# Order of the window stores and loads on SyncE's queue, and the layer 1 weights in seven parts, in a two-layer attention kernel

### What is the reference?

```
AC = jnp.einsum('bhid,bhjd->bhij', q + u_bias[None, :, None, :], k)
BD = jnp.einsum('bhid,hjd->bhij', q + v_bias[None, :, None, :], rp)
BD = _rel_shift(BD)
attn = jax.nn.softmax((AC + BD) * scale, axis=-1)
out = jnp.einsum('bhij,bhjd->bhid', attn, v)
...
# layer 0's gate: a dequantized ffn; layer 1: attention over 4 rows, a gate of 8 experts, 2 chosen
```

### Which lines change?

In each step of the loop SP issues the stores of pair k+3 ahead of the loads of pair k+2. The weights `wb` are no longer loaded in one DMA before the first store but in seven column parts, one each in steps 1 to 7 behind the step's loads; `wi` is issued behind the second pair's stores and the biases behind the third's. GpSimd's casts of `wi` come after the first step's two shifts. TensorE's one wait for `wb` counts the seven parts.

```diff
+B_PARTS = 7
+B_PART = -(-B_COLS // B_PARTS)
...
-            sp.dma_start(wi[:, :], w_int).then_inc(in_int, 16)
-            sp.dma_start(wb[:, :], pack_b).then_inc(in_wb, 16)
-            sp.dma_start(biases[:, :], pack_c).then_inc(in_bias, 16)
...
+            def load_weights(part):
+                columns = slice(part * B_PART, min((part + 1) * B_PART, B_COLS))
+                sp.dma_start(wb[:, columns], pack_b[:, columns]).then_inc(in_wb, 16)
+
             store_pair(0)
             load_pair(0)
             store_pair(1)
+            sp.dma_start(wi[:, :], w_int).then_inc(in_int, 16)
             load_pair(1)
             store_pair(2)
+            sp.dma_start(biases[:, :], pack_c).then_inc(in_bias, 16)
             for k in range(PHASES):
+                if k + AHEAD < PHASES:
+                    store_pair(k + AHEAD)
                 if k + LOAD_AHEAD < PHASES:
                     load_pair(k + LOAD_AHEAD)
-                if k + AHEAD < PHASES:
-                    store_pair(k + AHEAD)
+                if 1 <= k <= B_PARTS:
+                    load_weights(k - 1)
...
-            cast_weights()
-            cast_rest()
             inverse(2)
             normed(2)
...
                 shift(2 * k + 1)
+                if k == 0:
+                    cast_weights()
+                    cast_rest()
...
-                    pe.wait_ge(in_wb, 16)
+                    pe.wait_ge(in_wb, 16 * B_PARTS)
```

### What does the profiler show before the change?

How to read it: one execution, slowest core, us unless ns; L and a number is a source line. 1 busy time by engine, 2 the same in 40 slices (tenths; PEclk the granted TensorE clock), 3 DMA queues, 4 the chain that set the end, 5 groups by cost and what they waited for, 6 DMA issues and landing times.

```text
span 134.1 us, 2593 instructions; the slowest of 8 cores (125.5 to 134.1 us)
## 1 busy us (share of the span) xinstructions
PE 106.7 (80%) x890; PEld 63.3 (47%) x890; DVE 62.7 (47%) x219; ACT 59.1 (44%) x136; POOL 45.4 (34%) x76
## 2 busy tenths in 40 slices
PE   6979997797399964449999598866999955989541
PEld 2334533544268643241667464645477534355121
DVE  0438783740433423250452426356223393659973
ACT  4012992638333844312577535562164261353720
POOL 8118908518514222240223404243031260011550
PEclk9999999999955999955999999995599996586865
DMA  3899944593865754559545592955828500000001
GB/s 76 212 296 261 345 190 122 215 317 98 254 205 175 287 150 189 124 210 320 166 184 123 212 281 65 298 136 224 248 89 289 185 15 5 0 2 0 0 0 39
DMA packets 12639, 22.15 MB, mean 165 GB/s; under 512 B 1233, under 2 KB 3921, under 8 KB 12498
## 3 DMA queue, kind: packets, MB, share of 16 engines
q1 hardware_dynamic: 12338, 21.55, 50.5%
q10 hardware_dynamic: 288, 0.44, 1.5%
HBM read 12.42 MB, written 9.57 MB: 164 GB/s over the span
## 4 chain that ended last, share of the span: by engine, by line
PE 39%; DMA 36%; DVE 11%; issue 4%; SPq 4%; ACT 3%; DVEq 0%; ACTq 0%
DMA windows<-raw_sb 23%; DMA bd<-windows 8%; PE ps L1108 7%; DMA wa<-pack_a 5%; PE ps L1036 5%; PE ps L1126 5%; PE ps L1140 3%; PE ps L1075 3%; PE ps L1200 3%; SPq L294 2%; PE ps L1002 2%; SPq L302 2%; DVE s_sb L773 2%; PE ps L1042 1%; DVE attn L962 1%
## 5 line engine op out<-in xcount | busy, mean ns | idle before, releaser
L773 DVE CUSTOM_DVE_ANT_0 s_sb<-ps,bd 128x512 f32<-128x512 f32 x32 | 22.1, 690 | 48.1 <-DMA bd<-windows 23.1
L412 POOL TENSOR_SCALAR s_sb<-s_sb,s_max 128x512 f32<-128x512 f32 x32 | 22.3, 697 | 58.4 <-DVE s_max L773 57.9
L1126 PE MATMUL ps<-wa,s_sb 128*128 128x128 f32 x128 | 20.4, 308 | 11.1 <-DVE raw_sb L722 10.8
L520 ACT ACTIVATE prob<-ps 128x512 f32<-128x512 f32 x32 | 17.8, 595 | 23.8 <-PE ps L1126 23.8
L1108 PE MATMUL ps<-keys,qu 32*128 32x512 f32 x64 | 20.2, 698 | 4.9 <-DVE s_max L773 3.1
L510 ACT ACTIVATE raw_sb<-ps 128x512 f32<-128x512 f32 x32 | 17.4, 594 | 14.2 <-PE ps L1075 14.2
L1126 PEld LDWEIGHTS ps<-wa,s_sb 128*128 128x128 f32 x128 | 16.1, 157 | 15.5 <-DVE raw_sb L722 14.2
L1075 PE MATMUL ps<-rp,qv 32*128 32x512 f32 x64 | 19.0, 671 | 0.0
L1140 PE MATMUL ps<-prob,v_ext 128*32 128x128 f32 x256 | 11.2, 330 | 1.5 <-DVE o_nat L799 1.5
L1108 PEld LDWEIGHTS ps<-keys,qu 32*128 32x128 f32 x64 | 5.5, 198 | 11.1 <-issue 9.2
L1140 PEld LDWEIGHTS ps<-prob,v_ext 128*32 128x32 f32 x256 | 8.3, 131 | 4.7 <-issue 2.4
(11 more groups left out here) (143 smaller groups left out, 141.4 us busy)
## 6 DMA issues: line engine op xcount, KB each, us to landing
windows<-raw_sb SPq DMA_DIRECT2D x32, 288.0 KB, 4.1
bd<-windows SPq DMA_DIRECT2D x32, 256.0 KB, 3.1
wb<-pack_b SPq DMA_DIRECT2D x1, 1316.0 KB, 10.8
x<-x_all SPq DMA_DIRECT2D x4, 256.0 KB, 8.0
wi<-w_int SPq DMA_DIRECT2D x1, 576.0 KB, 8.4
wave<-waves ACTq DMA_DIRECT2D x1, 288.0 KB, 5.1
wa<-pack_a SPq DMA_DIRECT2D x1, 262.0 KB, 7.1
xo<-x_own SPq DMA_DIRECT2D x1, 192.0 KB, 4.2
```

Source lines behind the costliest of these rows:

```text
L412: pool.tensor_scalar(s_sb[:, u % S_RING, :], s_sb[:, u % S_RING, :], -1.0, s_max[:, u % (2 * S_RING):u % (2 * S_RING) + 1], ALU.mult, ALU. ...
L520: act.activation(prob_t(u), B(TURN[u % 2]).rearrange("p (c q) -> p c q", c=CHUNKS), ACT.Exp, scale=SCALE).then_inc(S["exped"], 1)
L773: dve.tensor_tensor_reduce(s_sb[:, u % S_RING, :], B(SCORE[u % 2]), bd_room(u), -1.0, BIG, ALU.add, ALU.min, s_max[:, u % (2 * S_RING):u % ...
L1126: ins = pe.transpose(B(TURN[u % 2])[:, i * P:(i + 1) * P], s_sb[:, u % S_RING, i * P:(i + 1) * P], ident)
```

### What were the times without the change?

| what | us |
|---|---|
| median of 3 runs (136.79 to 137.53) | 137.03 |
| the profiled execution | 135.94 |
| its span on the slowest core (8 cores: 125.5 to 134.1) | 134.1 |
| PE busy, DVE busy, ACT busy, POOL busy | 106.7, 62.7, 59.1, 45.4 |
| SP waiting at L302 for stores of `raw_sb` to land | 53.1 |

### What did the forecast say?

SP's queue order was taken to bound the loop, each step holding a store's flight. With it lifted, TensorE's 62 us floor plus 12 us allowance gave a 74 us loop, 12 us shorter: 125.5 us, range 119.5 to 131.5.

### Did it help?

New time over old: 0.8993, so faster.

The changed kernel takes 124.22 us (median of 4 runs, 123.12 to 125.65) beside 136.91 us before (4 runs, 136.6 to 137.53); the ratio is 0.8993, with a 95% interval of 0.8916 to 0.9071. The ratio leaves out the two runs after of 125.18 and 125.65 us, in which the cores of one die ran longer than the other's at a lower granted clock; the two medians alone give 0.907. Predicted were 125.5 us, 119.5 to 131.5. In the profiled executions the spans of the eight cores have a mean of 130.4 us before and 118.1 us after.

What follows compares the result with a forecast made beforehand.

Steps and rivals of the forecast that it cites:

- The queue's order sets the step, 5.4 us.: In the loop, SP's queue holds a whole store's flight in each step; sixteen steps make 86.00 us, 5.4 us each.
- two floors, of TensorE and of DMA: Left for the loop after the change: TensorE 62 us at full clock, DMA 59 us including the moved weights.
- The rate of full engines by which the moved weights were priced, 324 GB/s: In the loop, 201 / 0.62 = 324 GB/s, at which 1,316 and 576 KB of weights add 6 us of DMA.
- The loop gets 12 us shorter.: The loop from 22 to 108 us, 86.00 us long, was to take 74 us.
- The allowance of 12 us above the floor: In the loop, an estimated 12 us for imperfect overlap and the first three or four steps of store and load.
- Ahead of the loop nothing waits for the weights.: Before the loop, no wait for weights to remove; the casts, moved behind the first step, are off the path.
- The tail is unchanged.: The part of the kernel after 108 us stays as it was.
- The rival: loads stuck behind younger stores and weights: In SP's queue, loads take 6 us or more, VectorE waits as long as now, 139 us; slower had 0.05.

### Why was the prediction right, and where a step of it was not?

The main cause of the gain, from 136.91 to 124.22 us, is the order of stores and loads in SP's queue. With the order changed alone the kernel took 122.99 us, with the weights moved alone 136.77 us, on a chip where the kernel before took 136.19 us. In the old order the stores of the next pair stood behind loads that wait for the stores of this pair, so a step held one whole flight of a store. With the stores ahead, SP's wait for stores to land fell from 53.1 to 16.7 us on the slowest core, and from 49.5 to 14.1 us in the mean of the cores. Late in the loop a longer flight no longer lengthens the step: stores fly 6.1 us instead of 4.1 us in the median, and four steps take 18.1 us instead of 20.5 us. Early in the loop flights still do: from 36 to 60 us they are 60% of the chain on the slowest core.

- *The queue's order sets the step, 5.4 us.* Right. With the old order and the weights moved, one flight of a store followed the other after 5.3 us as before; with the new order four steps late in the loop took 18.0 us, 4.5 us each.
- *What is left is two floors, of TensorE and of DMA, about 60 us each.* Right in kind and nearly in size. On one core TensorE's work in the loop was 63.64 us at 0.93, 59.2 us at full clock, where 62 us were foreseen, and the DMA engines were busy for 0.81 x 72.9 = 59 us, as foreseen; on the slowest core it was 0.85 x 73.0 = 62 us. From 64 to 84 us TensorE of the slowest core was busy 19.29 of 20 us at a granted clock of 1.00. From 36 to 64 us the DMA engines of the eight cores were busy 0.91 to 0.98. The rate of full engines by which the moved weights were priced, 324 GB/s, was a little too high: that early stretch moved 266 GB/s at 0.98 on the slowest core.
- *The loop gets 12 us shorter.* It got 11.4 us shorter on the core the numbers came from, 11.0 us in the mean of the cores (from 82.2 to 71.2 us between first and last sum). Of the 11.4 us, 6.3 us are idle time of TensorE and 5.1 us its busy time, as the mean granted clock rose from 0.88 to 0.93. The allowance of 12 us above the floor, for imperfect overlap and the slow first steps, stood on no row. The loop took 72.9 - 59.2 = 13.7 us beyond TensorE's work at full clock, 9.3 us of it idle time and 4.4 us of it a clock that did not stay fully up. That the allowance came so near is luck in part.
- *Ahead of the loop nothing waits for the weights.* Wrong, and this is the step that failed: it put their place in the queue at nothing. They were issued without a wait, but they stood in the same queue ahead of the first stores: on one core 5.6 us passed before from the first stores to their loads (14.56 to 20.20 us), and 2.1 us after. The first sum hardly felt it, at 23.1 us before and 22.7 us after in the mean of the cores, but the next ones did: under the new order the fifth sum came at 36.3 us with all weights in front and at 33.5 us with them moved, 2.8 us earlier. The term did not show in the time, because the change took it back, and that the two are of one size is luck. The integer weights, now between the second pair's stores and that pair's loads, delay these loads: 5.05 us passed between the two on one core, and 3.21 us with the integer weights in front again and the rest of the change kept. There the last sum came 2.9 us earlier, at 91.0 instead of 93.9 us, and the kernel took 121.37 us (118.46 to 123.64, beside 123.12 to 125.65 for the change). And the weights that the change moved, which the prediction did price, at 6 us of DMA time, slow the early steps: the 5th to 17th sums took 29.5 us, 27.7 us with the integer weights in front, and 26.4 us with all weights in front. So what the seven parts cost there and what the integer weights cost is not cleanly parted, but together they cost the 3 us that the start had won, and moving the weights gained nothing: the order alone took 122.99 us.
- *The tail is unchanged.* Nearly: from the last sum to the end of the span it was 130.4 - 105.3 = 25.1 us in the mean before and 118.1 - 93.9 = 24.2 us after. On one core the granted clock there was 0.70 before and 0.89 after.
- *The rival: loads stuck behind younger stores and weights fly 6 us or more, and VectorE waits as before.* The flight came nearly true, 5.6 us in the median against 3.1 us, but the wait did not: VectorE's wait for loads halved, from 21.4 to 10.5 us in the mean of the cores, and from 23.1 to 13.7 us on the core the numbers came from.

The 5.6 us from the first stores to their loads behind the weights, and the 2.1 us without, fit a queue whose transfers are worked off in order. The Trainium skill, "DMA: Bandwidth & Descriptors", section "Queues, rings and completion order", states that on each DMA engine the descriptors of one issuing queue are consumed in ring order; this case's traces agree as far as these two times go, 5.6 and 2.1 us, but no run here tells it from a sharing of the engines among all transfers in flight.

### What carries over to other kernels?

In a queue that issues in order, put what can go at once ahead of what has to wait: here one exchange of two lines gave the whole 10%. A transfer that nothing waits for may still delay what stands behind it in the queue, so look at the flight of the first transfer that matters, not only at the waits. When a wait is removed, ask which engines are then full, and whether bulk loads can move to where those engines have slack and still land in time: here, issuing the seven parts of the weights three steps later was too late, and the kernel took 128.97 us instead of 124.22 us.

### What did the runs show of the hardware?

On most cores the full DMA engines moved less than expected: shares of 0.91 to 0.98 from 36 to 64 us went with 266 to 304 GB/s on the eight cores of the changed kernel, stores and loads of HBM mixed, which is 271 to 318 GB/s for a share of 1. The rate of the kernel before, 201 GB/s at 0.62, had suggested 324 GB/s. One core did move 325 GB/s at 1.00, from 38 to 58 us. The Trainium skill, "HBM Reference", section "Specifications (TRN2)", gives about 358 GB/s of HBM bandwidth for a core with its neighbour busy; no stretch of 20 us read in these traces came to it. What part of the difference lies in the size of the packets (4097 for 7.44 MB from 36 to 64 us on the slowest core) and what in the mixture of directions was not tried.

The clock fell after one wait. With the seven parts of the weights issued three steps later, TensorE sat idle in step 11 for 1.75 to 4.24 us on seven cores, and their granted clock from there to the last sum was 0.68 to 0.81 in the mean, down to the lower level (0.50, 1.2 GHz) on the way. On the eighth core it was idle for 0.58 us there, and the clock stayed at 1.00, as it did on all cores of the changed kernel, which has no such wait.
